# A third whole slot, for one neighbour in the other tile, with half counts on GpSimd and other array layouts

**Trace summary.** How to read it: one execution, slowest core, us unless ns; L and a number is a source line. 1 busy time by engine, 2 the same in 40 slices (tenths; PEclk the granted TensorE clock), 3 DMA queues, 4 the chain that set the end, 5 groups by cost and what they waited for, 6 DMA issues and landing times. The chain is left out here.

```text
span 271.8 us, 9164 instructions
## 1 busy us (share of the span) xinstructions
PE 249.9 (92%) x2690; PEld 196.4 (72%) x2690; DVE 240.1 (88%) x788; ACT 225.3 (83%) x740; POOL 98.4 (36%) x264
## 2 busy tenths in 40 slices
PE   7764999999999999999998999999999999999970
PEld 2433667888777786878787787868787878877770
DVE  4787789999999999999999899999999988987941
ACT  2435799999899989989898999899899999987720
POOL 0013122244352342433432533434334435332264
PEclk9975799999999999999999999999999999999985
DMA  7983021000405050321305040403213020200012
GB/s 218 341 259 96 4 51 68 19 4 8 135 2 137 2 134 4 71 66 23 112 0 135 0 135 0 125 12 80 63 28 112 15 47 2 59 5 2 0 25 61
DMA packets 28839, 18.09 MB, mean 67 GB/s; under 512 B 17664, under 2 KB 28032, under 8 KB 28800
## 3 DMA queue, kind: packets, MB, share of 16 engines
q1 hardware_dynamic: 28800, 17.63, 23.3%
HBM read 15.52 MB, written 2.10 MB: 65 GB/s over the span
## 5 line engine op out<-in xcount | busy, mean ns | idle before, releaser
L1523 DVE SCALAR_TENSOR_TENSOR sums<-ring,sums 128x256 f32<-128x256 f32 (+9 forms) x320 | 113.2, 392 | 13.0 <-PE ring L1147 11.2
L1147 PE MATMUL ring<-hot,vh 128*128 128x128 bf16 (+8 forms) x704 | 120.9, 272 | 0.9 <-ACT ring L791 0.5
L1147 PE MATMUL ring<-hot,vl 128*128 128x128 bf16 (+8 forms) x704 | 119.3, 269 | 0.0
L791 ACT COPY ring<-u_sb 128x72 f32<-128x72 f32 (+15 forms) x288 | 80.6, 336 | 2.8 <-DVE sums L1523 2.3
L1147 PEld LDWEIGHTS ring<-hot,vh 128*128 128x128 f16 (+1 forms) x704 | 58.4, 102 | 15.2 <-issue 4.1
L591 POOL TENSOR_TENSOR vl<-vf,vh 128x384 f16<-128x384 f32 x32 | 30.2, 944 | 91.6 <-ACT vh L749 64.0
L1147 PEld LDWEIGHTS ring<-hot,vl 128*128 128x128 f16 (+1 forms) x704 | 58.4, 102 | 4.8
L1499 DVE TENSOR_SCALAR hot<-slotT 128x1024 bf16<-128x1024 f16 (+7 forms) x128 | 37.7, 336 | 0.0
L786 ACT COPY ring<-u_sb 128x512 f32<-128x512 f32 x48 | 28.8, 601 | 0.7 <-DVE sums L1523 0.7
L699 ACT ACTIVATE junk<-bx,key 128x128 bf16<-128x128 f32 x64 | 22.7, 371 | 6.1 <-PE bx L981 6.1
L707 ACT CAST maskT<-bx 128x512 bf16<-128x512 f32 x32 | 18.6, 586 | 9.6 <-PE bx L999 8.9
(11 more groups left out here) (97 smaller groups left out, 441.3 us busy)
## 6 DMA issues: line engine op xcount, KB each, us to landing
adj_sb<-adj SPq DMA_DIRECT2D x16, 512.0 KB, 4.1
x_all<-x SPq DMA_DIRECT2D x4, 512.0 KB, 7.7
x_sb<-x SPq DMA_DIRECT2D x16, 128.0 KB, 3.4
xT_sb<-xT SPq DMA_DIRECT2D x16, 128.0 KB, 3.8
out<-o_sb SPq DMA_DIRECT2D x16, 128.0 KB, 2.1
wts<-weights SPq DMA_DIRECT2D x1, 417.0 KB, 4.6
cst_general<-general SPq DMA_DIRECT2D x1, 256.0 KB, 6.8
cst_half<-half SPq DMA_DIRECT2D x1, 137.0 KB, 3.4
```

The source lines that it names most:

```text
L791: last = eng.copy(view(pair, part, unit, piece), v if slots == 1 else v.unsqueeze(3).broadcast_to([P, n, cap, slots]))
L1147: return eng.matmul(to if part == "main" else to[g * HT:g * HT + HT], values, selection, start=False, stop=final, skip_group_check=True)
L1523: eng.scalar_tensor_tensor(out=to, in0=view(pair, part, unit, piece), scalar=0.0, in1=to, op0=ALU.max, op1=ALU.add).then_inc(added[part], 1)
```

**Timings so far.**

- time, median of 3 runs: 274.21 us (273.86 to 276.47)
- the profiled execution: 273.6 us, span 271.8 us, mean granted clock 0.959
- TensorE busy: 249.9 us (92%), 2690 matmuls
- VectorE busy: 240.1 us (88%)
- ScalarE busy: 225.3 us (83%)
- GpSimd busy: 98.4 us (36%)

**Reference program.**

```python
mask = (adj > 0.0).astype(x.dtype)            # (32, 256, 256)
W1a, W1b = (W1[:F], W1[F:])                   # F = 64, H = 192, O = 64
xj_proj = x @ W1a
diff = x[:, :, None, :] - x[:, None, :, :]
h = relu(xj_proj[:, :, None, :] + diff @ W1b + b1)
hm = einsum('bjkh,bjk->bjh', h, mask)
deg = sum(mask, axis=-1)
return layernorm(x + hm @ W2 + deg[..., None] * b2)
```

**Patch.** Two slots stay whole in the own tile (OWN), and a third is whole in the other tile (OTHER): the first neighbour there, selected by one comparison of both tiles' slot numbers with `first_beyond`. It replaces the slot of 128 columns that took both source tiles. Counts are raised to at least 2 (own) and 1 (other), so that the numbering of the remaining neighbours starts behind the whole slots. The mask is first added in halves by GpSimd, and VectorE counts over 64 elements instead of 128. adj, x and the output lie in memory pair by pair, so that each partition's row is contiguous; the host reorders them. x as a whole is loaded ahead of the weights. All engines' lists of tasks have another order, in the start, in the loop and in the drain; TensorE's is shown. The filler matmuls before the first gather (`keep_busy`) go from 12 + 12 to 14 + 5 + 2 + 2 + 3 + 3.

```diff
-OWN = 2
+
+
+OWN, OTHER = 2, 1
 SMALL, NSMALL = 6, 6
-CAPS = [128, 118, 96, 70, 48, 28, 18, 10] + [SMALL] * NSMALL
+CAPS = [118, 96, 72, 48, 28, 16, 10] + [SMALL] * NSMALL
 BIG_SLOTS = len(CAPS) - NSMALL
 
 
 
-PIECES = ([("own", j, P, 1) for j in range(OWN)] + [("rest", s, CAPS[s], 1) for s in range(BIG_SLOTS)]
+PIECES = ([("own", j, P, 1) for j in range(OWN)] + [("other", 0, P, 1)] + [("rest", s, CAPS[s], 1) for s in range(BIG_SLOTS)]
           + [("small", BIG_SLOTS, SMALL, NSMALL)])
 NPIECES, SMALL_PIECE = len(PIECES), len(PIECES) - 1
 
...
-            before_own=earlier + (MARK - OWN) * np.eye(P),
-            before=earlier + MARK * np.eye(P),
+            before=earlier + (MARK - OWN) * np.eye(P),
+            first_beyond=np.broadcast_to(
+                np.array([MARK + sum(c > r for c in CAPS) for r in range(P)])[None, :], (P, P)),
             small_marks=np.broadcast_to(
...
+            whole_slots=np.broadcast_to(
+                np.array([OWN if t == k else OTHER for _ in range(2) for t in range(NT) for k in range(NT)])[None, :],
+                (P, 2 * 2 * NT)),
...
-                eng.dma_start(adj_sb[pair.side][:, :, :], adj_v[pair.data]).then_inc(adj_loaded[pair.side], 16)
+                eng.dma_start(adj_sb[pair.side][:, :, :].rearrange("p c n -> p (c n)"), adj[pair.data]).then_inc(adj_loaded[pair.side], 16)
...
-            eng.dma_start(wts[:, :], weights[:, :]).then_inc(weights_loaded, 16)
             x_all_v = x.rearrange("g n f -> (g n f)").rearrange("(p c m) -> p c m", p=P, c=X_CHUNKS)
             for c in range(X_CHUNKS):
                 eng.dma_start(x_all[:, c, :], x_all_v[:, c, :]).then_inc(x_all_loaded[c], 16)
-                if c == 0:
-                    load_x(Pair(0, 0))
-                    load_xT(Pair(0, 0))
+                if c == X_CHUNKS - 2:
+                    eng.dma_start(wts[:, :], weights[:, :]).then_inc(weights_loaded, 16)
+            load_x(Pair(0, 0))
+            load_xT(Pair(0, 0))
...
+            def add_halves(pair):
+
+                eng.wait_ge(masked, pair.n + 1)
+                if pair.follows(2):
+                    eng.wait_ge(counted, pair.n - 1)
+                m = mask[pair.side][:, :, :].rearrange("p c (k n) -> p (c k) n", k=NT)
+                eng.tensor_tensor(halves[pair.side][:, :, :], m[:, :, 0:P // 2], m[:, :, P // 2:P],
+                                  ALU.add).then_inc(halves_added, 1)
+
...
+                old, new, second, third = pair.at(-1), pair.at(1), pair.at(2), pair.at(3)
+                if has(1):
+                    degree_bias(new)
                 if has(2):
                     corrections(second)
-                if has(1):
-                    degree_bias(new)
+                if has(3):
+                    add_halves(third)
                 if has(-1):
                     moments(old)
+                if has(1):
+                    residual(new)
+                if has(-1):
                     centre(old)
+                if has(2):
+                    low_v(second, 0)
+                if has(3):
+                    degrees(third)
+                if has(-1):
+                    scale(old)
+                if has(2):
+                    low_v(second, 1)
 
...
-                        last = eng.matmul(b[:, at:at + P], (before_own if k == t else before)[:, :],
+                        last = eng.matmul(b[:, at:at + P], before[:, :],
                                           maskT[:, g * NT + k, t * P:t * P + P], start=True, stop=(k == t))
                         if k != t:
-                            last = eng.matmul(b[:, at:at + P], own_rest[pair.side][:, c:c + 1].to_broadcast([P, P]),
+                            last = eng.matmul(b[:, at:at + P], least[pair.side][:, g, t * (NT + 1):t * (NT + 1) + 1].to_broadcast([P, P]),
                                               perm16(pair.side, c), start=False, stop=True)
...
-                    unsort_y(old)
+                new, second, third = pair.at(1), pair.at(2), pair.at(3)
                 if has(0):
                     gather(pair, "main", 4)
-
-            keep_busy(12)
+                if has(1):
+                    excess_main(new)
+                if has(0):
+                    gather(pair, "tail", 3)
+                if has(2):
+                    turn_masks(second, 0)
+                if has(0):
+                    gather(pair, "main", 5)
+                if has(1):
+                    gather(new, "tail", 0)
+                if has(2):
+                    turn_masks(second, 1)
+                    number_slots(second, 0)
+                if has(0):
+                    gather(pair, "main", 6)
+                if has(1):
+                    gather(new, "tail", 1)
+                if has(2):
+                    sort_x(second)
+                    excess_tail(second)
+                    number_slots(second, 1)
+                if has(1):
+                    gather(new, "main", 0)
+                    turn_perm(new)
+                if has(2):
+                    hidden_u_main(second)
+                    hidden_u_tail(second)
+                if has(1):
+                    gather(new, "tail", 2)
+                    gather(new, "main", 1)
+                if has(2):
+                    hidden_v(second)
+                if has(1):
+                    gather(new, "main", 2)
+                if has(0):
+                    project(pair)
+                if has(3):
+                    keys(third)
+                if has(1):
+                    gather(new, "main", 3)
+                if has(0):
+                    unsort_y(pair)
+
+            keep_busy(14)
             eng.wait_ge(consts_loaded["half"], 16)
             keys(Pair(0, 0))
+            keep_busy(5)
             add_weights_up()
-            keep_busy(12)
+            keep_busy(2)
             turn_masks(Pair(0, 0), 0)
             turn_masks(Pair(0, 0), 1)
-            number_slots(Pair(0, 0), 0)
-            set_banks()
+            keep_busy(2)
             add_x_up()
             sort_x(Pair(0, 0))
             excess_tail(Pair(0, 0))
+            number_slots(Pair(0, 0), 0)
             number_slots(Pair(0, 0), 1)
+            keep_busy(3)
             hidden_u_main(Pair(0, 0))
             hidden_u_tail(Pair(0, 0))
+            keep_busy(3)
             hidden_v(Pair(0, 0))
+            set_banks()
             keys(Pair(0, 1))
+            excess_main(Pair(0, 0))
+            gather(Pair(0, 0), "tail", 0)
+            gather(Pair(0, 0), "main", 0)
+            turn_masks(Pair(0, 1), 0)
+            turn_masks(Pair(0, 1), 1)
+            gather(Pair(0, 0), "tail", 1)
+            number_slots(Pair(0, 1), 0)
+            sort_x(Pair(0, 1))
+            excess_tail(Pair(0, 1))
+            number_slots(Pair(0, 1), 1)
+            turn_perm(Pair(0, 0))
+            hidden_u_main(Pair(0, 1))
+            hidden_u_tail(Pair(0, 1))
+            gather(Pair(0, 0), "tail", 2)
+            gather(Pair(0, 0), "main", 1)
+            hidden_v(Pair(0, 1))
+            gather(Pair(0, 0), "main", 2)
+            keys(Pair(0, 2))
+            gather(Pair(0, 0), "main", 3)
             run(eng, body)
...
-                eng.wait_ge(masked, pair.n + 1)
+                eng.wait_ge(halves_added, pair.n + 1)
                 if pair.follows(2):
                     eng.wait_ge(rest_ready, pair.n - 1)
                     eng.wait_ge(deg_ready, pair.n - 1)
-                eng.tensor_reduce(counts[pair.side][:, :, :].rearrange("p g c -> p (g c)"),
-                                  mask[pair.side][:, :, :].rearrange("p c (k n) -> p (c k) n", k=NT), AX.X,
-                                  ALU.add).then_inc(counted, 1)
-
-            def count_own_rest(pair):
-
-                tiles = counts[pair.side][:, :, :]
+                eng.tensor_reduce(counts[pair.side][:, :, :].rearrange("p g c -> p (g c)"), halves[pair.side][:, :, :],
+                                  AX.X, ALU.add).then_inc(counted, 1)
+
+            def count_least(pair):
+
                 eng.wait_ge(counted, pair.n + 1)
                 if pair.follows(2):
                     eng.wait_ge(slots_ready, 2 * (pair.n - 1))
-                own = own_rest[pair.side][:, :].rearrange("p (g t) -> p g t", g=2)
+                flat = least[pair.side][:, :, :].rearrange("p g c -> p (g c)")
+                tiles = counts[pair.side][:, :, :].rearrange("p g c -> p (g c)")
                 if pair.general:
-                    eng.tensor_scalar(own, tiles[:, :, 0::NT + 1], -float(OWN), None, ALU.add).then_inc(own_rest_ready, 1)
+                    eng.tensor_scalar(flat, tiles, 0.0, None, ALU.add).then_inc(least_ready, 1)
                 else:
-                    eng.tensor_scalar(own, tiles[:, :, 0::NT + 1], -float(OWN), 0.0, ALU.add,
-                                      ALU.max).then_inc(own_rest_ready, 1)
+                    if not pair.follows(1):
+                        eng.wait_ge(consts_loaded["single"], 16)
```

(205 more changed lines are left out.)

335 lines of the change are left out of this document (114 added, 221 removed).

**Effect.** The edit saved 2.9% of the run time.

The kernel after takes 267.04 us (median of 4 runs, 265.7 to 267.81), the one before 274.62 us beside it: a ratio of 0.9709, 95% interval 0.9644 to 0.9774. The profiled execution took 266.68 us, its span is 264.9 us.

A forecast was written before the change was run, and what follows sets the result against it. The steady stretch was taken to set most of the time, its limit moving from TensorE to VectorE and ScalarE. 8 us from the pairs and 2 from the start gave 274.2 - 8 - 2 = 264 us, range 258 to 270.

The forecast's parts named there:

- The 8 us: Steady stretch: 0.55 us less a pair over 15 pairs, 8 us in all.
- 3% of friction: Steady stretch: some 3% added over the engines' busy times, so that a pair takes about 13.85 us.
- The pace of a pair: Steady stretch: 14.4 us a pair before, from two mask counts, and about 13.85 us after, 0.55 less.
- TensorE's columns: Steady stretch: 2048 matmul columns a pair fewer at 0.45 ns each, 0.9 us less of 14.1, 13.2 remaining.
- The limit moves to VectorE and ScalarE: Steady stretch: TensorE's saving not paid in full, with VectorE at 13.4 and ScalarE at 13.45 us a pair.
- VectorE's selection: New two-tensor comparison over 512 elements on VectorE: about 0.65 us, against 0.45 for the slot it replaces.
- The count: Count on VectorE: from 1.2 us to about 0.6 with half the elements.
- The order of tasks: Strongest contrary case: static order makes seeds or selection 0.7 us a pair late, saving lost, 277 us; slower given 0.03.
- The start: Before the steady stretch: x loaded ahead of the weights and more filler matmuls give back 2 us.
- The drain: End of the kernel: left equal, no change in time.

**Why the prediction was right in its time, and where its steps failed.**

**The main cause.** The gain comes from the third whole slot, which takes 2048 columns a pair off TensorE, and is cashed only together with the new order of tasks, loads and layouts: 7.1 us with both, 1.1 with the slot alone, none with the others alone. With the slot alone taken back (half counts, order, loads and layouts left), the kernel after went from 267.0 to 273.7 us, the time of the kernel before (273.9 beside it); with the slot alone put into the kernel before, that kernel went only from 273.9 to 272.8 us; the kernel with the new order, loads, layouts and filler matmuls, but neither the slot nor the half counts, took 274.5 us, and with the slot added to these 266.9.

**The time.** 264 us were forecast, with 258 to 270 as the range; 267.0 us were measured, a gain of 7.6 where 10 were forecast. The direction and the mechanism that starts it (fewer TensorE columns in the steady stretch) were right. By the spans of the two profiled executions 6.9 us went: the pairs gave 9.0 us where 8 were forecast, the start lost 2.2 where it was to give 2, and the end stayed equal, as forecast. So the forecast was 3.1 us too good, nearly all of it by the start, and the larger gain of the pairs covered a quarter of that miss. The 8 us are in part luck: they stood on a limit of VectorE and ScalarE and on 3% of friction that was a guess, and the runs show another limit.

**The pace of a pair.** The forecast took 14.4 us before, from the mask counts of the third and the sixteenth pair (21.95 and 209.06 us), and 13.85 after. By the last addition into the sums, from the first pair to the twelfth, it was 14.91 us and became 14.21: 0.70 less where 0.55 was forecast. The third pair's count lies in the start, where the counts come irregularly (the second to the fifth at 18.12, 21.95, 29.89 and 45.01 us, and from there on about 15 us apart); so the base was too small by half a microsecond a pair.

**TensorE's columns.** 0.9 us a pair less was forecast. Undoing the slot in the new order cost 0.57 us a pair (14.78 against 14.21), so about two thirds of it reaches the pace; that the saving isn't paid in full was forecast rightly. With the slot in the old order almost none does: TensorE's busy time in the 187 us stretch (51 to 238 us) fell from 183.3 to 177.5 us while the pace stayed at 14.88 us, and its waits for the residual sum and for x grew to 9.5 us.

**"The limit moves to VectorE and ScalarE".** The forecast let these two engines keep back part of TensorE's saving. For VectorE this step failed. In the kernel after TensorE is the engine without a wait, 186.97 of 187 us busy, and VectorE has room: with its full count put back (1207 ns instead of 676) its busy time in the stretch rose by 3.7 us and the kernel took 266.9 us, the same. Halving the count on GpSimd gave nothing that shows in either order: in the old order with the slot it gave 272.2 us (beside 273.1 for the kernel before) where the slot alone gave 272.8 (beside 273.9). Shares of 98, 96 and 93% were read as three limits almost alike, but VectorE went from 96% to 98% of the stretch and the time stayed. ScalarE, 96% busy in the kernel after, wasn't tried.

**VectorE's selection** was sized at 0.65 us by the permutation's comparison over as many elements; it took 0.418. The permutation compares with f32 ranks and writes f32, the selection reads f16 and writes bf16, so other types were taken for the same work; which of them makes the difference wasn't tried. The count was sized well, 0.6 against 0.676. It doesn't bear on the time, as the run with the full count shows; the selection's 0.2 us was not tried apart.

**The order of tasks** had no term of its own in the forecast; it stood there only as the way to lose the saving. It is the second condition of the gain. With slot and half counts in the old lists the kernel took 272.2 us; with the new loads and layouts besides, 270.9; with the new lists and fillers as well, 267.0. The pace went 14.93, 14.47, 14.21 us. With the first step TensorE's wait of 4.2 us for x went, with the second its wait of 5.3 us for the residual sum. The kernel with the slot alone agrees that these waits hold the pace: its first two steps, with 0.7 us of them together, take 14.2 to 14.3 us, the later ones, with 1.0 us a step, 15.1. No run takes away one of them and nothing else.

**The start** was forecast 2 us shorter, by x loaded ahead of the weights and by more filler matmuls. It became 2.2 us longer, by the first pair's end (47.80 to 49.99 us), and the last maximum over x, which was to come earlier, began at 15.79 instead of 14.41 us. The scales of the first layer's weights need both x and the weights. The forecast looked at one of these two inputs and forgot the one that the change put behind it: the weights were first used at 12.60 instead of 7.30 us. In the old lists the new loads and layouts alone moved the first pair's end from 48.15 to 50.14 us, because VectorE waited 3.5 us for the weights ahead of its maxima over x, and the scaled weights began 3.1 us later. In the kernel after, VectorE takes three of the maxima first, and the scaled weights begin only 1.1 us later (18.77 against 17.63), so the late weights needn't be the whole 2.2 us. With the new loads, lists and fillers, but neither slot nor half counts, the first pair ended at 48.67 us; there the granted clock from 25 to 34 us was 0.81, against 0.62 in the kernel after. How the 2.2 us divide stays open. The granted clock of the stretch from 17 to 34 us did rise from 0.60 to 0.80, but it also stood at 0.80 with the old fillers and the new loads, so the fillers aren't shown to be worth anything.

**The drain** was left equal, and it stayed so: from the sixteenth pair's last sum to the end it is 10.5 us before and 10.4 after. The last two of the fifteen steps took 21.6 us before and 19.4 after, 2.3 less. With slot, half counts and loads in the old lists they took 21.1 us, and with the new lists and neither slot nor half counts 20.0, so most of this is the lists'.

**What to carry to other kernels.**

Where several engines are over 90% busy under fixed lists of tasks, taking work off one of them need not shorten anything: here 2048 matmul columns a pair gave 1.1 us (273.9 to 272.8) in the old order and 7.6 (274.5 to 266.9) in the new one. Look whether the engine's busy share stays and the period falls, or the busy share falls and the period stays. Then go for the waits of the engine that was relieved, by name (here a load and one small sum), and change the order with the work, not after it. Measure a period by one event that comes once a round in the middle of the run, and when a load is moved ahead, price the load that it overtakes.

**What the runs showed of the hardware that wasn't expected.**

VectorE's mask and GpSimd's operations take turns when they meet. In the kernel after, GpSimd's sum of 4 elements begins 0.2 to 0.4 us behind VectorE's mask in twelve of the sixteen pairs, and a low half of v on GpSimd is still running when the mask begins. The middle three lines are from the timeline of one pair; the first and last are each operation's lengths over the run (ns, least/median/most):

```profile
L536 POOL TENSOR_TENSOR deg<-counts x16: 198/645/651, 8.0 to 223.8; 128x4 f32<-128x4 f32 x16
```

```profile
66.60 0.91 POOL L605 TENSOR_TENSOR vl<-vf,vh 128x384 f16<-128x384 f32 x1 [4.11 <-ACT vf L777]
...
67.28 0.78 DVE L1367 TENSOR_SCALAR mask<-adj_sb 128x1024 bf16<-128x1024 f32 x1
...
67.47 0.64 POOL L536 TENSOR_TENSOR deg<-counts 128x4 f32<-128x4 f32 x1
```

```profile
L1367 DVE TENSOR_SCALAR mask<-adj_sb x16: 681/788/946, 4.2 to 209.4; 128x1024 bf16<-128x1024 f32 x16
```

The sum of 4 elements takes 0.20 us in the first three pairs, where no mask runs beside it, and 0.64 to 0.65 us beside the mask: in all twelve pairs it ends 0.05 to 0.06 us behind the mask's end (here 68.11 and 68.06 us). The mask, 684 ns in the median and 695 at most in the kernel before, has a median of 788 here, and it is not the small sum that makes it longer: in all thirteen pairs where it begins beside a low half of v it ends 0.54 to 0.55 us behind that operation's end (here 67.51 us), and in one of them, with 0.79 us, no small sum runs. It takes up to 946 ns where it begins soonest. With the half sums in the old order an own slot's selection took up to 636 ns against its median of 284; in the first case GpSimd's centring (from 61.12 to 61.73 us) was running when the two selections began at 61.28 us. The Trainium skill ("GPSIMD Engine Reference", Specifications) says that the two engines share their SBUF interfaces, with contention for VectorE's instructions in a 2-port mode or with two SBUF inputs; the longer times agree with that, and no run here shows which port it is.

The waits of one engine on a single DMA of 128 KB show though the DMA queues are busy only 21% of the stretch: x took 3.4 us to land in the median before and 2.1 us after, and TensorE's wait for it, 3.3 us in the stretch before, went with the new loads (their order and their layout weren't tried apart).

Matmuls of 236 columns begin 0.1 us apart in the timeline of the kernel after, with the granted clock at 1.00, its upper level of 2.4 GHz, while each is shown as 0.26 us long:

```profile
67.58 0.26 PE L1168 MATMUL ring<-hot,vh 128*128 128x236 bf16 x1
67.68 0.26 PE L1168 MATMUL ring<-hot,vl 128*128 128x236 bf16 x1
```

That is 0.42 ns a column. By the Trainium skill ("TensorE: Matmul & The Clock Gate", Step-by-step: what each phase is for) one column enters each cycle; the trace agrees. The busy time of TensorE is a union of such long bars, so a TensorE that is 100% busy means that none of its waits shows, not that every cycle streams a column.
